# Setup rebuilt, low halves taken one step later, and the ends of the feed-forward stage rearranged, in an adaLN transformer block on one core

## What was changed

- Setup: the positional rows of QS and KS are loaded by six transfers, before the first splits are stored; the fill of rows 96 to 128 of KS with ones goes from POOL to ACT; the tables of bias are asked for later.
- Weight quantiser: the step that masks the exponent on DVE goes; the scaled magnitudes are made by ACT as bfloat16 with Abs into three buffers (two float32 buffers before); the normalising product of chunk 0 goes from DVE to POOL; its maxima are taken before the gates are made.
- The two centrings of sequence 1 go from DVE to ACT.
- WGU's full copies alternate between two buffers.
- Attention: DVE takes the low halves of queries and keys after the second bias and the third maximum of the unit, and not ahead of them.
- Start of the feed-forward: the first gate and up products are spread over three places from the second last unit on; ACT runs a Silu of one column ahead of its last evacuation.
- End: the last two tiles are transposed as a whole into two banks, with a bank of their own for the down product of the last tile; in the last two steps of DVE the inverse stands ahead of the add, and the residual behind it.

The diff, cut to its core (left out: declarations, counters of LayerNorm's semaphores that follow from the moved centrings, and a function of ACT that only moves up):

```diff
@@ -179,7 +181,7 @@
 
 
         ptf = PT[:, :, :, :].rearrange("p a h n -> p (a h n)")
-        w_help = [ptf[:, i * GU:(i + 1) * GU] for i in range(2)]
+        w_lift = [ptf[:, i * GU // 2:(i + 1) * GU // 2].bitcast(BF16) for i in range(3)]
         w_am, w_ns, w_sc, w_in = ([ptf[:, 2 * GU + (3 * i + n) * 2 * FI:2 * GU + (3 * i + n + 1) * 2 * FI]
                                    for n in range(3)] for i in range(4))
 
...
@@ -469,11 +471,25 @@
                 sp.dma_start(dst, pairs).then_inc(done, 16)
 
 
-            sp.wait_ge(consts_made, 3)
+            sp.wait_ge(su_ready, 14)
             for g in range(NG):
                 sp.wait_ge(pos_lo, g + 1)
                 sp.dma_start(pos_d[g].rearrange("a s p n -> (s p) a n"), POSHL[g]).then_inc(pos_stored[g], 16)
             mod_rows_next(1)
+
+            def pos_in(table, lo, side, part):
+
+                size = DH * HG * S
+                src = bass.AP(tensor=pos_d.tensor, offset=2 * size * part + size * side,
+                              ap=[[HG * S, DH], [4 * size, NG], [1, HG * S]])
+                sp.dma_start(table[lo:lo + DH].rearrange("p (g h) n -> p g (h n)", g=NG), src).then_inc(pos_loaded, 16)
+
+            sp.wait_ge(ones_made, 1)
+            for g in range(NG):
+                sp.wait_ge(pos_stored[g], 16)
+            for n, parts in enumerate(((0, 0), (1, 0), (0, 1))):
+                pos_in(QS, 64 + DH * n, 0, parts[0])
+                pos_in(KS, 64 + DH * n, 1, parts[1])
 
             def qk_out(b, g):
                 wait(sp, qk_loaded[g], 64 * b)
@@ -488,21 +504,6 @@
 
             for g in range(2):
                 qk_out(0, g)
-
-            def pos_in(table, lo, side, part):
-
-                size = DH * HG * S
-                src = bass.AP(tensor=pos_d.tensor, offset=2 * size * part + size * side,
-                              ap=[[HG * S, DH], [4 * size, NG], [1, HG * S]])
-                sp.dma_start(table[lo:lo + DH].rearrange("p (g h) n -> p g (h n)", g=NG), src).then_inc(pos_loaded, 16)
-
-            for g in range(NG):
-                sp.wait_ge(pos_stored[g], 16)
-            for g in range(NG):
-                pairs_in(QS, 64, pos_d, g, 0, 0, 1, pos_loaded)
-                pairs_in(KS, 64, pos_d, g, 1, 0, 0, pos_loaded)
-            pos_in(QS, 96, 0, 0)
-            pos_in(KS, 96, 1, 1)
 
             def qk_in(b, g):
 
...
@@ -731,42 +733,42 @@
             def scale_weights(n):
 
                 pool.wait_ge(w_stepped, n + 1)
-                nc.gpsimd.tensor_tensor(blocks(w_chunk[n]), blocks(w_help[n % 2]), spread(w_ns[n], 2 * FI), ALU.mult)\
+                nc.gpsimd.tensor_tensor(blocks(w_chunk[n]), blocks(w_chunk[n]), spread(w_ns[n], 2 * FI), ALU.mult)\
                     .then_inc(w_rounded, 1)
 
+            rstd(0)
             for kc in range(KC):
                 pool.wait_ge(su_evac, 2 * kc + 2)
                 nc.gpsimd.tensor_tensor(WT[:, 1, kc, :], WTF[:, kc, :], WT[:, 0, kc, :], ALU.subtract).then_inc(wt_low, 1)
-            rstd(0)
             for t in range(QT):
                 if t not in POOL0_SKIPS:
                     modulate(0, t)
 
-            pool.wait_ge(ln_h, QT)
-            pool.wait_ge(su_ready, 14)
-            nc.gpsimd.memset(KS[96:128, :, :].bitcast(F32), TWO_ONES).then_inc(consts_made, 1)
-            pool.wait_ge(consts_made, 3)
+            pool.wait_ge(w_scaled, 1)
+            nc.gpsimd.tensor_tensor(blocks(w_chunk[0]), blocks(w_chunk[0]), spread(w_in[0], 2 * FI), ALU.mult)\
+                .then_inc(w_normed, 1)
             rstd(1)
             for kc in range(KC):
                 first_x_low(kc, kc)
             for g in range(2):
                 qk_low(0, g, FIRST.index(f"p{g}"))
-            scale_weights(0)
-            rstd(2)
+            rstd(2, (ln_xn, QT))
             for g in range(2, NG):
                 qk_low(0, g, FIRST.index(f"p{g}"))
+            scale_weights(0)
             scale_weights(1)
-            scale_weights(2)
             for t in range(QT):
                 modulate(1, t)
-            rstd(3)
+            scale_weights(2)
+            rstd(3, (ln_xhat, 2 * QT))
 
             def low_weights(n):
 
                 pool.wait_ge(w_full, n + 1)
                 kc, n = divmod(n, 3)
                 cols = slice(S * n, min(GU, S * n + S))
-                nc.gpsimd.tensor_tensor(WGU[:, 1, kc, cols], OT[:, 0:cols.stop - cols.start], WGU[:, 0, kc, cols],
+                full = (OT, QF)[(3 * kc + n) % 2]
+                nc.gpsimd.tensor_tensor(WGU[:, 1, kc, cols], full[:, 0:cols.stop - cols.start], WGU[:, 0, kc, cols],
                                         ALU.subtract).then_inc(w_low, 1)
 
             for u in range(LEAD):
...
@@ -939,9 +941,7 @@
             def lift_weights(n):
 
                 act.wait_ge(w_normed, n + 1)
-                if n >= 2:
-                    act.wait_ge(w_rounded, n - 1)
-                nc.scalar.activation(w_help[n % 2], w_chunk[n], ACT.Copy, scale=MAGIC).then_inc(w_lifted, 1)
+                nc.scalar.activation(w_lift[n], w_chunk[n], ACT.Abs, scale=MAGIC).then_inc(w_lifted, 1)
 
             for g in range(NG):
                 nc.scalar.activation(POSHL[g][:, 0], su(10 + g), ACT.Copy, scale=svec[:, 0:1]).then_inc(pos_hi, 1)
...
-            bias_tables(1)
             lift_weights(0)
+            act.wait_ge(su_ready, 14)
+            act.wait_ge(consts_made, 2)
+            nc.scalar.activation(KS[96:128, :, :].rearrange("p h n -> p (h n)").bitcast(F32),
+                                 two_ones[96:128, :].broadcast_to([32, H * S // 2]), ACT.Copy).then_inc(ones_made, 1)
             act.wait_ge(wt_low, KC)
             for kc in range(KC):
                 evac_xT(0, kc, kc, first_bank(kc))
             max_tables(3)
-            bias_tables(2)
             for g in range(NG):
                 idx = FIRST.index(f"p{g}")
                 evac_qk(0, g, idx, first_bank(idx))
-                if g == 1:
+                if g == 0:
                     lift_weights(1)
                     lift_weights(2)
+            bias_tables(1)
             for g in (2, 3):
                 act.wait_ge(pos_stored[g], 16)
             for n in range(2):
                 idx = FIRST.index(f"v{n}")
                 evac_v(0, n, idx, first_bank(idx))
+            bias_tables(2)
+            centre_in(X, 0, range(QT), ln_xhat)
             bias_tables(3)
             act.wait_ge(consts_made, 2)
             for t in range(QT):
...
@@ -1029,12 +1041,14 @@
                 act.wait_ge(su_ready, 14 + n + 1)
                 b = PS[:, 3 + n % 4, :]
                 if n < 6:
-                    if n:
-                        act.wait_ge(w_low, n)
+                    act.wait_ge(split_lo, NG)
+                    if n > 1:
+                        act.wait_ge(w_low, n - 1)
+                    full = (OT, QF)[n % 2]
                     kc, k = divmod(n, 3)
                     w = min(GU - S * k, S)
                     nc.scalar.activation(WGU[:, 0, kc, S * k:S * k + w], b[:, 0:w], ACT.Copy, scale=WLIFT)
-                    nc.scalar.activation(OT[:, 0:w], b[:, 0:w], ACT.Copy, scale=WLIFT).then_inc(w_full, 1)
+                    nc.scalar.activation(full[:, 0:w], b[:, 0:w], ACT.Copy, scale=WLIFT).then_inc(w_full, 1)
                     return
                 act.wait_ge(su_ready, 23)
                 n -= 6
...
@@ -1050,6 +1064,8 @@
                     evac_weights(n)
                 if u % QT == QT - 1:
                     evac_m(0, u // QT, FIRST.index(f"m{u // QT}"))
+                if u == QT:
+                    centre_in(Xn, 1, range(QT), ln_xn)
 
             def evac_out(b, g):
 
...
@@ -1109,9 +1118,9 @@
                 if prep and u in (6, 7):
                     if u == 6:
                         act.wait_ge(misc_ready, misc(b, "xT1") + 1)
-                    centre_in(X, 2 * b, ALL[2 * (u - 6):][:2], ln_xhat)
+                    centre_in(X, 2 * b + 2, ALL[2 * (u - 6):][:2], ln_xhat)
                 if prep and u == 17:
-                    centre_in(Xn, 2 * b + 1, ALL[0:2], ln_xn)
+                    centre_in(Xn, 2 * b + 3, ALL[0:2], ln_xn)
 
             ALL = range(QT)
 
...
@@ -1154,6 +1163,8 @@
                     f_xlift(F_LIFT[u])
                 if u in F_XT:
                     f_evac_xT(F_XT[u], F_XT[u] % 2)
+            act.wait_ge(svec_made, 4)
+            nc.scalar.activation(warm[:, :], svec[:, :], ACT.Silu).then_inc(silu_warm, 1)
             evac_out(B - 1, NG - 1)
 
 
...
@@ -1191,14 +1202,22 @@
                 nc.scalar.activation(f_hz, f_hn, ACT.Abs, scale=MAGIC).then_inc(f["hz"], 1)
                 if inside(2):
                     f_evac_xT(t + 2, j % 2)
-                if inside(-1):
+                if inside(-1) and inside(1):
                     f_evac_hT(t - 1, (j - 1) % 2, 0)
+
+            whole = PS[:, 1:3, :].rearrange("p b n -> p (b n)")[:, 0:KD * P].rearrange("p (c n) -> p c n", n=P)
+
+            def f_evac_last(t, s):
```

(144 more changed lines are left out.)

10 lines of the change are left out of this document (6 added, 4 removed).

## The program it belongs to

```python
# x: 8 x 512 x 256; 16 heads of 16; INNER = 704
mod = (silu(c) @ wmod).reshape(8, 6, 1, 256)
sa, ca, ga, sb, cb, gb = (mod[:, i] for i in range(6))      # ga, gb pushed to |.| >= 0.25
h = layernorm(x) * (1 + ca) + sa
x = x + ga * attn(h)
h = layernorm(x) * (1 + cb) + sb
x = x + gb * ffn(h)

def attn(x):                       # disentangled: token and position scores, relative bias
    pos_k, pos_q = split(pe @ w_pos.T)
    tok_k, tok_q, tok_v = split(layernorm(x, gamma, beta) @ w_tok.T)
    attn = (tok_q . tok_k + pos_q . pos_k) / scale + bias_table[k - q + 256]
    return softmax(attn) @ tok_v

def fp4_quant_dequant(x):          # blocks of 16 along the last dimension
    scale = max(max(abs(block)) / 6, 1e-12)
    return GRID[searchsorted(MID, abs(block / scale))] * sign(block) * scale

def ffn(x):                        # every operand is quantised, the weights too
    h = silu(q(x) @ q(w_gate).T) * (q(x) @ q(w_up).T)
    return q(h) @ q(w_down).T
```

## Where the time went without the edit

| | before |
|---|---|
| median of 3 runs | 932.71 us (927.57 to 933.65) |
| profiled execution, its own time | 933.03 us |
| span of the profiled execution | 931.2 us |
| PE busy | 799.3 us (86%) |
| DVE busy | 830.6 us (89%) |
| ACT busy | 644.7 us (69%) |
| POOL busy | 641.4 us (69%) |
| mean granted TensorE clock | 0.963 of full speed |

### Profiler output for the unedited kernel

The page is one execution under the profiler, slowest core; times in us unless marked ns, Lnnn a source line. Parts: engine busy times, 40 slices in busy tenths (PEclk is TensorE's granted clock), DMA queues, the critical chain, the costliest instruction groups (busy, mean ns, idle before and its releaser), DMA issues.

```text
span 931.2 us, 15460 instructions
## 1 busy us (share of the span) xinstructions
PE 799.3 (86%) x4020; PEld 343.8 (37%) x4020; DVE 830.6 (89%) x2162; ACT 644.7 (69%) x1255; POOL 641.4 (69%) x685
## 2 busy tenths in 40 slices
PE   3545898898899989989989989987679999999996
PEld 1222222332332323323323323322236666666664
DVE  3799899999989989989989989998689999999983
ACT  3341698998998898898898898876535545444441
POOL 2357676986986887887788887672356666666662
PEclk9876899999999999999999999998999999999999
DMA  9886212122122122132132122120021112220310
GB/s 303 287 263 185 63 36 81 57 86 80 59 86 81 52 92 70 49 105 69 35 106 72 47 66 76 49 86 13 6 75 58 58 57 86 67 75 31 92 40 23
DMA packets 58263, 77.32 MB, mean 83 GB/s; under 512 B 8168, under 2 KB 48752, under 8 KB 58176
## 3 DMA queue, kind: packets, MB, share of 16 engines
q1 hardware_dynamic: 52096, 63.61, 22.1%
q10 hardware_dynamic: 6080, 12.73, 3.9%
HBM read 58.08 MB, written 17.97 MB: 82 GB/s over the span
## 4 chain that ended last, share of the span: by engine, by line
PE 41%; ACT 22%; issue 12%; DVE 11%; POOL 1%; DMA 1%; ACTq 1%; SPq 1%; DVEq 0%; POOLq 0%
PE PS L1873 12%; PE PS L1914 9%; ACT PT L1060 8%; PE PS L1795 5%; PE PS L1741 4%; DVE PS L1370 4%; PE PS L1778 3%; PE PS L1905 3%; ACT PM L1060 3%; ACT PT L1068 2%; DVE PT L1396 2%; ACT Xn L1074 2%; PE PS L1777 2%; ACT QHL L970 2%; DVE mx L1370 1%
## 5 line engine op out<-in xcount | busy, mean ns | idle before, releaser
L1370 DVE CUSTOM_DVE_ANT_0 PS<-PS,arena 128x512 f32<-128x512 f32 x512 | 342.8, 708 | 4.7 <-PE PS L1741 3.7
L1741 PE MATMUL PS<-KS,QS 112*128 112x512 f16 x512 | 200.1, 397 | 50.5 <-DVE mx L1370 34.4
L1060 ACT ACTIVATE PT<-PT 128x512 f32<-128x512 f32 (+1 forms) x288 | 207.6, 724 | 34.5 <-DVE PT L1396 20.9
L1778 PE MATMUL PS<-QS,KS 114*128 114x512 f16 x512 | 166.9, 388 | 21.2 <-ACT PM L1068 11.1
L708 POOL TENSOR_TENSOR PT<-PT,arena 128x512 f32<-128x512 f32 x120 | 151.5, 1272 | 35.7 <-ACT PT L1068 35.2
L1396 DVE TENSOR_TENSOR PT<-PS,arena 128x512 f32<-128x512 f32 x224 | 153.0, 685 | 12.9 <-PE PS L1778 12.2
L708 POOL TENSOR_TENSOR PM<-PM,arena 128x512 f32<-128x512 f32 x120 | 150.4, 1269 | 16.0 <-ACT PM L1068 15.7
L1795 PE MATMUL PS<-PT,Vc 128*32 128x512 f32 x768 | 141.3, 623 | 12.3 <-ACT PM L1060 5.4
L1741 PEld LDWEIGHTS PS<-KS,QS 112*128 112x128 f16 x512 | 49.9, 98 | 221.6 <-DVE mx L1370 117.5
L1873 PE MATMUL PS<-WGU,Vn 128*128 128x512 f16 (+1 forms) x576 | 126.5, 366 | 5.6 <-DVE arena L1577 2.9
L1914 PE MATMUL PS<-WDN,arena 128*128 128x256 f32 (+1 forms) x384 | 100.7, 393 | 1.9 <-ACT arena L1172 1.9
(11 more groups left out here) (176 smaller groups left out, 1319.9 us busy)
## 6 DMA issues: line engine op xcount, KB each, us to landing
qk_d<-QHL SPq DMA_DIRECT2D x32, 256.0 KB, 2.1
QS<-qk_d SPq DMA_DIRECT2D x64, 128.0 KB, 2.8
KS<-qk_d SPq DMA_DIRECT2D x64, 128.0 KB, 2.8
arena<-rows_h ACTq DMA_DIRECT2D x4, 1792.0 KB, 11.0
X<-x SPq DMA_DIRECT2D x8, 512.0 KB, 3.8
MODL<-mod_d SPq DMA_DIRECT2D x16, 256.0 KB, 3.7
wraw<-x SPq DMA_DIRECT2D x8, 512.0 KB, 3.6
x_d<-wraw SPq DMA_DIRECT2D x8, 512.0 KB, 2.9
```

The costliest lines, as they stand in the source:

```text
L1060: nc.scalar.activation(p, p, ACT.Exp).then_inc(done, 1)
L1370: nc.vector.tensor_tensor_reduce(out=score_bank(N_S * g + t), in0=score_bank(N_S * g + t), in1=G[:, HG * g + t // QT, x0:x0 + S][:, ::-1], ...
L1741: nc.tensor.matmul(score_bank(N_S * g + t), QS[0:ROWS_S, h, P * qt:P * (qt + 1)], KS[0:ROWS_S, h, :], start=True, stop=True).then_inc(s_re ...
L1778: nc.tensor.matmul(bank, KS[0:ROWS_ST, h, P * kt:P * (kt + 1)], QS[0:ROWS_ST, h, :], start=not (j in OUTER and bias_on_pe(u, o)), stop=Tru ...
```

## Measured

Run time went down by 1.2%.

| | before | changed |
|---|---|---|
| median | 930.95 us (927.57 to 933.65, 4 runs) | 919.36 us (916.78 to 920.86, 4 runs) |
| ratio of the times, 95% interval | | 0.9875 (0.9849 to 0.9901) |
| profiled execution, its own time | 933.03 us | 920.46 us |
| its span | 931.2 us | 918.6 us |
| mean granted TensorE clock | 0.963 | 0.972 |

The kernel became 1.25% faster, 11.6 us by the medians. The profiled execution of before (933.03 us) is a long one of its kind: later runs of the same kernel had medians of 928.9 us (8 runs) and 930.0 us (17 runs).

A forecast was written before the change was run, and what follows sets the result against it. It took each place to have its own limit: DVE with transfers in the setup, PE and ACT in much of attention's idle stretch. Gains of 7, 6, 3 and 5 us sum to 21 us, so 912 us, range 899 to 924.

The forecast's parts named there:

- The setup: Up to the first scores: about 8 us of work leaves DVE, scores start as early as DVE allows; 7 us gained.
- The later low halves: Attention stage: a bias and a maximum fill DVE's 19.6 us idle in 28 waits for ACT; a third counted, 6 us.
- The stage change: Attention to feed-forward: first gate and up products and the 1.28 us table load leave the path to first silu; 3 us.
- The end: Last down products: whole transposes ahead hide transposes and evacuations between them, residual no longer delays last quantisation; 5 us.

## Looking back

### Why the prediction was right on the time, and where its terms missed

The forecast was 912 us (899 to 924), as a sum of four gains of 7, 6, 3 and 5 us. The kernel took 919.36 us, inside the range and faster by 11.6 us, about half of the forecast gain. The sum was too high by 7.4 us and the range held because it was wide: one of the four terms gave next to nothing, and two others fell short.

**The main cause.** Two parts of about the same size carry the gain. The rebuilt setup: with it taken back, and all else kept, the kernel took 924.45 us against 919.36 us, so it is worth 5.1 us. The rearranged start and end of the feed-forward stage: this same kernel with the old setup is 4.5 us faster than the kernel before (928.9 us in that round), and the low halves have next to no part in that. In the profiled executions, from the last bias to the end the kernel before needs 269.0 us (12.0 + 233.6 + 23.4) and the changed one 264.3 us (7.6 + 235.4 + 21.3), 4.7 us less, and with the old setup the same stretch is 264.0 us. The later low halves carry nothing that can be told from the spread: alone on the kernel before they gave a ratio of 1.0005 (0.9988 to 1.0022). The 2 us or so that remain of the 11.6 us are within the spread of the medians.

**The setup, forecast at 7 us.** Right in kind, mis-sized: 5.1 us. The step was that DVE works almost without a pause, that about 8 us of its work go, and that the scores then start as early as DVE's work allows. DVE did finish 12.5 us sooner (63.82 against 76.28 us). But up to 76.28 us it had been idle for 21.5 us, 10.5 of them in waits for ACT's copies of the modulation rows; only 5.8 us of the 12.5 are busy time that went, and 6.7 us are waits. (One of the two centrings, of 1.38 us, stood behind the first maximum and couldn't count.) And the first scores hung on transfers: DVE then stood idle for 8.38 us, and with 6.4 us of extra work put on DVE at that place the kernel took 918.74 us. What held the scores was the form of the positional loads that the change brought: six transfers that write 16 partitions each, at 115 GB/s with the transfer engines busy nearly all the time, and behind them the stores of the first halves, issued at 55.18 us and landed at 66.6. With the old form that mostly writes 32 partitions, at the new place, these stores landed 7.4 us after their issue in place of 11.5, and the kernel took 915.73 us. So the earlier loads help, and their form takes 3 to 4 us back in the setup.

**The later low halves, forecast at 6 us.** The step counted a third of DVE's 19.6 us of idle time in 28 waits as gain, with TensorE and ACT limiting "much of the same stretch". This is the step that failed: the runs show that nearly the whole of it is limited elsewhere. On the kernel before, the move took the 19.6 us away and added 20.3 us of waits for TensorE's scores, at 930.34 against 930.0 us. In the changed kernel, with the low halves put back, 19.7 us of idle time returned and 18.5 us of waits for scores went, at 920.23 against 919.36 us.

ACT's copies of the weighed values, four per sequence, show it too. Their intervals where the clock is at full level are 18.1, 17.3, 16.8 and 18.6 us with the low halves early (the kernel before, and the changed one with them put back), and 18.4 to 19.4, 16.3, 17.1 and 18.6 us with them late. From the first to the 25th copy, six sequences, the changed kernel takes 424.9 us (120.8 to 545.7) and the one with the low halves put back 425.0 us (118.9 to 543.9). What is won in one interval is lost in two others. The 1.1 us by which the whole stage differs between these two lie behind the 25th copy.

**What made the attention stage 5.2 us shorter in the profile.** At least 3.4 us of it is the clock of one execution. The kernel before has two intervals of that series that are 18.5 us long where the same interval of other sequences takes 16.8; two windows of it are these (us, busy time of PE, PE's weight loads, DVE, ACT, POOL, then PEclk, DMA share and GB/s), with the same interval of another sequence ahead of them:

```profile
229.60:246.40 16.80, 15.51 (x94) 6.59 (x95) 16.77 (x52) 14.69 (x28) 14.16 (x18) 1.00 0.14 45
300.30:318.80 18.50, 17.16 (x94) 6.84 (x95) 17.14 (x52) 14.77 (x28) 14.34 (x18) 0.91 0.14 44
443.60:462.10 18.50, 17.21 (x95) 6.93 (x96) 17.14 (x52) 14.77 (x29) 14.37 (x18) 0.91 0.12 41
```

The same instructions took 1.7 us longer each time, with the granted clock at 0.91 in place of 1.00. The changed kernel has no such interval between 120 and 600 us. The mean granted clock moves between runs of one kernel, too: with the low halves alone it went from 0.959 (935.35 us) to 0.967 (926.86 us) in 12 runs. But the drops go with the setup in what was kept. In the five profiled executions with the new setup the clock is at 1.00 from 120 to 595 us; the three with the old one have two such drops (the kernel before), three (the low halves alone) and one (all but the setup changed). Over the runs the mean granted clock was 0.968 to 0.976 with the new setup and 0.959 to 0.969 with the old one. So fewer drops may be a part of the 5.1 us of the setup, beside the earlier first scores; why the setup should lead to them is open, and no run tests it.

**The stage change, forecast at 3 us.** Right in kind and size. The step was that the first gate and up products and the table load leave the path to the first Silu. From the last bias to the first gated product the kernel became 4.4 us shorter, of which the stretch of the feed-forward gave 1.8 us back: 2.6 us. The table load of 1.28 us left the path, and so did the gate and up products. Where the 1.8 us went was only read from the chain of waits, not tested: it passes the load of the modulation rows of sequence 1, which took 5.29 us.

**The end, forecast at 5 us.** The step was that whole transposes ahead of the two last down products hide the transposes and evacuations between them, and that the last quantisation comes earlier. Right in kind, mis-sized: 2.1 us. The transposes and evacuations between the two down products did vanish: the two took 9.8 us (918.26 to 928.07) and take 7.0 us. But the first down product now starts 11.1 us after the last gated product (908.45 - 897.33) and not 10.5 us (918.26 - 907.79), since it stands behind the transposes of the last tile, which wait for that tile's quantisation. The forecast added the hidden transposes and the earlier quantisation, and overlooked that the second is spent on this new wait. Putting the product ahead of those transposes let it start 9.05 us after, but then transposes and evacuation stand between the products again; the stretch is 20.2 us in place of 21.3, no more than its higher clock explains, and whether that clock comes from the order is open. The granted clock was also below its full level at the end of the kernel before (0.81 and 0.85 from 915.7 to 926.0 us): the down product of 4.51 us takes 3.05 us at full clock, so a part of the 4.51 us that the forecast read as cost was the clock.

### What to carry to other kernels

Idle time of an engine is worth only what the next engine in the cycle can take up: before counting a share of it, look which engine's wait would grow, and expect the whole to move there when the period is set by it (19.6 us of idle time gone, 20.3 us of waits come, 930.34 against 930.0 us). Split the time up to an engine's last operation into busy time and waits before pricing what is taken off it. When work is taken off an engine that shares the limit with transfers, price the transfers next, by the rate of the very form that the change gives them: fewer and larger loads that write fewer partitions can be slower than more and smaller ones. And compare stages of single executions only after the windows with a lower granted clock are named.

### What the runs showed of the hardware that was not expected

Six transfers into 16 partitions each kept the transfer engines busy nearly all the time at 115 GB/s; the mix with mostly 32 partitions moved 157 GB/s in the same 8 us, and the kernel before reached 196 GB/s from 58 to 66 us with such loads. Stores issued behind them pay as well: the loads that wait for two stores of 256 KB started 11.1 to 11.5 us after the issue of these stores behind the six loads, and 7.4 us after it behind the mix.

The lower clock level (1.2 in place of 2.4 GHz) comes back for a short time inside a stage whose instructions repeat exactly. In the kernel before, PE was busy for 2.07 of the 3.50 us ahead of such a drop, and the granted clock of the next window was 0.56. One sequence earlier PE was busy for 2.07 of the 3.50 us at the same place, and no drop followed, so the busy time ahead doesn't tell the two apart:

```profile
228.90:232.40 3.50, 2.07 (x9) 0.53 (x7) 3.50 (x11) 2.92 (x7) 1.44 (x3) 1.00 0.22 75
232.40:235.90 3.50, 3.50 (x26) 1.82 (x26) 3.50 (x11) 3.12 (x5) 3.42 (x4) 1.00 0.02 5
```

```profile
299.50:303.00 3.50, 2.07 (x9) 0.51 (x7) 3.50 (x11) 2.84 (x6) 1.44 (x2) 1.00 0.23 77
303.00:306.50 3.50, 3.50 (x13) 0.80 (x14) 2.78 (x8) 1.69 (x3) 3.42 (x5) 0.56 0.01 2
```

Each drop cost 1.7 us in the intervals above. How many an execution has can be seen in profiled ones alone; but the mean granted clock of one and the same kernel ran from 0.959 to 0.967 over 12 runs, and its time from 935.35 to 926.86 us at these ends. That is more than several of the effects that this study was to separate.
